# Cross-attention stack: results kept in PSUM, media attention by head parity, earlier K/V weights, new orders

### What does this kernel compute?

```python
# layer 0, gated memory read: x [32,64,256], memory = ctx [32,64,128]
m = memory @ W_mem.T; attn = softmax(x @ m.T / 16); c = attn @ m
x = rmsnorm(x + sigmoid([x, c] @ W_gate.T + b) * c) * w
# layer 1: two experts v/l, chosen by token; 16 heads of 16, then a cross attention of 16 heads of 8
n = rms(x) * w_in; q, k, v = split(where(vm, n @ v_qkv, n @ l_qkv))
x += where(vm, a @ v_dense, a @ l_dense)       # a = causal softmax attention with rotary q, k
x += softmax(cq @ ck.T / sqrt(8)) @ cv @ cdense
n = rms(x) * w_post
x += where(vm, silu(n @ v_gate) * (n @ v_up) @ v_down, silu(n @ l_gate) * (n @ l_up) @ l_down)
# layers 2 and 3, "media": 16 heads of 64, k, v = split(ctx @ Wkv)
x += tanh(attn_gate) * (softmax(ln(x) @ Wq @ k.T / 8, masked) @ v) @ Wo
x += tanh(ff_gate) * gelu(ln(x) @ W1) @ W2
```

### Which lines change?

Scores, the gate-up product, the gelu results and the scaled norm rows are changed in their PSUM bank, where a copy in SBUF was worked on; the banks are drained later. The media attention goes by head parity: of a pair of heads, the even ones are on the first 64 partitions and the odd ones on the last 64, and a product uses 64 partitions with no zeros beside. Keys and values of layers 2 and 3 have buffers of their own. The softmax scale is put into the queries. Layer-1 rows are scaled twice by ScalarE (share of either expert times the norm), where VectorE multiplied by masks along columns; layer-2 and -3 rows and several high f16 parts move from VectorE to ScalarE. Layer 3's K/V weights are loaded fourth among the weight loads, into the place of layer 2's last part, and that part comes last. The written orders of all engines and the table of banks are new. Not shown: the layer-1 attention by the same parity, spreading of its keys from PSUM, the setup of the shares, the orders, the table.

```diff
-        WKV = wB
-        W4 = KV4_N + SHIFT * CHUNK
+        WKV = {2: wB[:, WM_K:WM_Q], 3: wB[:, WM_2:WM_N]}
+        W4 = SHIFT * CHUNK
...
+        KMt = {n: tiles(f"km{n}", [P, PR, NB, S]) for n in (2, 3)}
+        VMt = {n: tiles(f"vm{n}", [P, NB, PR // 2, 2, HDM]) for n in (2, 3)}
...
+            parts = [(wA[:, a:z], A["w1"][:, a:z], done) for (a, z), done in zip(W1_PARTS, s_w1)]
+            a, z = WM_PARTS[0]
+            parts[1:1] = [(wB[:, a:z], A["w2"][:, a:z], s_wm[0][0])]
+            parts[3:3] = [(WKV[3], A["w3"][:, a:z], s_wm[1][0])]
+            parts += [(wB[:, a:z], A["w2"][:, a:z], done) for (a, z), done in zip(WM_PARTS[1:-1], s_wm[0][1:-1])]
+            for to, src, done in parts:
+                sp.dma_start(to, src).then_inc(done, 16)
...
-                    for use in (f"k{c}.2", f"v{c}.2"):
+                    for use in (f"k{c}.3", f"v{c}.3"):
                         n, v, _, _ = counts[use, g]
                         sp.wait_ge(filled[n], v)
-            a, z = WM_PARTS[0]
-            sp.dma_start(WKV[:, a:z], A["w3"][:, a:z]).then_inc(s_wm[1][0], 16)
-            for (a, z), done in zip(WM_PARTS[1:], s_wm[0][1:]):
-                sp.dma_start(wB[:, a:z], A["w2"][:, a:z]).then_inc(done, 16)
+            a, z = WM_PARTS[-1]
+            sp.dma_start(wB[:, a:z], A["w2"][:, a:z]).then_inc(s_wm[0][-1], 16)
...
             def m_v(n, g, c):
                 ps, done = fill(pe, f"v{c}.{n}", g)
                 pe.wait_ge(s_wm[n - 2][0], 16)
-                mm(ps[:], [(cT[g], WKV[:, WM_V + c * 512:WM_V + (c + 1) * 512])]).then_inc(done, 1)
+                for b in range(NB):
+                    for a in range(2):
+                        at = WM_V + a * INNER // 2 + c * D
+                        last = mm(ps[of_sequence(a), b * D:(b + 1) * D], [(cT[g][:, of_sequence(b)], WKV[n][:, at:at + D])])
+                last.then_inc(done, 1)
...
             def m_s(n, g, c):
                 ps, done = fill(pe, f"s{c}.{n}", g)
                 pe.wait_ge(s_set["media"], 1)
-                if n == 2:
-                    read(pe, f"k{c}.{n}", g)
-                else:
-                    pe.wait_ge(sM[g]["k4"], c + 1)
-                read(pe, f"q{c}.{n}", g)
+                for i in range(NC):
+                    read(pe, f"k{i}.{n}", g)
+                    read(pe, f"q{i}.{n}", g)
                 nc.tensor.matmul(heads(ps[:]), bf_masks[:, C_ID:C_ID + P],
-                                 media_bias[:, g, :].unsqueeze(1).broadcast_to([P, NH // NC, S]), start=True, stop=False)
+                                 media_bias[:, g, :].unsqueeze(1).broadcast_to([P, HH, S]), start=True, stop=False)
+                own = of_sequence(c)
+                for r in range(PR):
+                    for b in range(NB):
+                        last = nc.tensor.matmul(ps[of_sequence(b), r * S:(r + 1) * S], Q[g][own, r, of_sequence(b)], KMt[n][g][own, r, b, :],
+                                                start=False, stop=r == PR - 1)
+                last.then_inc(done, 1)
+
+            def m_pT(n, g, c):
+                probs_T(f"t{c}.{n}", f"s{c}.{n}", g, c)
+
+            def m_pv(n, g, c):
+
+                ps, done = fill(pe, f"pv{c}.{n}", g)
+                for i in range(NC):
+                    read(pe, f"v{i}.{n}", g)
+                    read(pe, f"t{i}.{n}", g)
+                own = of_sequence(c)
                 for j in range(NJ):
-                    r = c * NJ + j
                     for b in range(NB):
-                        last = nc.tensor.matmul(ps[of_sequence(b), j * P:(j + 1) * P], Q[g][:, r, of_sequence(b)],
-                                                KM[g][:, r, b].rearrange("p a s -> p (a s)"), start=False, stop=j == NJ - 1)
-                last.then_inc(done, 1)
-
-            def m_pT(n, g, c):
-                probs_T(f"t{c}.{n}", att["media"], g, c, 2 * (n - 2) + c + 1)
-
-            def m_pv(n, g, c):
-
-                ps, done = fill(pe, f"pv{c}.{n}", g)
-                if n == 2:
-                    read(pe, f"v{c}.{n}", g)
-                else:
-                    pe.wait_ge(sM[g]["v4"], c + 1)
-                read(pe, f"t{c}.{n}", g)
-                for j in range(NJ):
-                    r = c * NJ + j
-                    for b in range(NB):
+                        at = j * P + b * S
                         for a in range(2):
-                            own = slice(a * HDM, (a + 1) * HDM)
-                            at = j * P + b * S
-                            last = mm(ps[own, at:at + S], [(VM[g][:, b, r, own], probs(g, r, b))])
+                            last = nc.tensor.matmul(ps[of_sequence(a), at:at + S], VMt[n][g][own, b, j, a, :], PT[a][g][own, at:at + S],
+                                                    start=True, stop=True)
                 last.then_inc(done, 1)
...
+                    act.wait_ge(a["row"], row_step(name, c, layer, "max"))
+                    for h in range(HH):
                         own = slice(h * S, (h + 1) * S)
-                        last = nc.scalar.activation(e[c][g][:, own], ps[:, own], ACT.Exp, scale=scale, bias=mx[c][g][:, 2, h:h + 1],
+                        last = nc.scalar.activation(ps[:, own], ps[:, own], ACT.Exp, bias=mx[c][g][:, 0, h:h + 1],
                                                     accum_out=mx[c][g][:, 1, h:h + 1])
-                    last.then_inc(done, 1)
+                    last.then_inc(a["exp"], 1)
                 else:
-                    read(act, use, g)
-                    nc.scalar.activation(e[c][g][:], e[c][g][:], ACT.Exp, scale=scale).then_inc(a[g]["exp"], 1)
+                    act.wait_ge(a["row"], row_step(name, c, layer, "shift"))
+                    nc.scalar.activation(ps[:], ps[:], ACT.Exp).then_inc(a["exp"], 1)
...
             def l1_rows(g, at):
-                act.wait_ge(s1[g]["r"], at + 1)
-                nc.scalar.activation(xn[g], x[g], ACT.Copy, scale=stats[g][:, 9:10]).then_inc(s1[g]["xn"], 1)
+                if at == 1:
+                    act.wait_ge(s1[g]["r"], at + 1)
+                    nc.scalar.activation(xn[g][:, 0:D], x[g], ACT.Copy, scale=stats[g][:, 9:10]).then_inc(s1[g]["xn"], 1)
+                else:
+                    act.wait_ge(s1[g]["rr"], at // 2 + 1)
+                    nc.scalar.activation(xn[g][:, 0:D], x[g], ACT.Copy, scale=stats[g][:, 10:11])
+                    nc.scalar.activation(xn[g][:, D:2 * D], x[g], ACT.Copy, scale=stats[g][:, 11:12]).then_inc(s1[g]["xn"], 1)
...
             def m_k(n, g, c):
-                act.wait_ge(s_set["zeros"], 2)
                 ps, done = full(act, f"k{c}.{n}", g)
-                if n == 2:
-                    for a in range(2):
-                        own = slice(a * HDM, (a + 1) * HDM)
-                        last = copy(KM[g][own, c * NJ:(c + 1) * NJ, :, a, :], ps[own, :].rearrange("p (r b s) -> p r b s", b=NB, s=S))
-                else:
-                    last = copy(K4[g][:, c * NJ * P:(c + 1) * NJ * P], ps[:])
-                last.then_inc(done, 1)
+                copy(KMt[n][g][:, c * NJ:(c + 1) * NJ].rearrange("p r b s -> p (r b s)"), ps[:]).then_inc(done, 1)
 
             def m_v(n, g, c):
-                act.wait_ge(s_set["zeros"], 3)
                 ps, done = full(act, f"v{c}.{n}", g)
-                for b in range(NB):
-                    v = ps[of_sequence(b), :].rearrange("p (r a d) -> p r a d", a=2, d=HDM)
-                    for a in range(2):
-                        rows, r = of_sequence(a), slice(c * NJ, (c + 1) * NJ)
-                        if n == 2:
-                            dst = VM[g][rows, b, r, a * HDM:(a + 1) * HDM]
-                        else:
-                            dst = V4[g][rows, :].rearrange("p (b r d) -> p b r d", b=NB, d=HDM)[:, b, r, :]
-                        last = copy(dst, v[:, :, a, :])
-                last.then_inc(done, 1)
+                copy(VMt[n][g][:, :, 2 * c:2 * c + 2].rearrange("p b j a d -> p b (j a d)"), ps[:].rearrange("p (b i) -> p b i", b=NB)).then_inc(done, 1)
+
+            def m_rows(n, g, i):
+                act.wait_ge(sM[g]["nb"], 2 * (n - 2) + i + 1)
+                nc.scalar.activation(xn[g][:, 0:D], x[g], ACT.Identity, scale=stats[g][:, 9:10], bias=stats[g][:, 10:11]).then_inc(sM[g]["xn"], 1)
+
+            def m_y(use, n, g, at):
+                act.wait_ge(sM[g]["y"], at)
+                ps, _ = full(act, use, g)
+                copy(ym16[g][:, 0].rearrange("p k t -> p (k t)"), ps[:, 0:D]).then_inc(sM[g]["yhi"], 1)
...
-                ps, done = full(act, f"w1{c}.{n}", g)
-                nc.scalar.activation(e[c][g][:], ps[:], ACT.Gelu)
-
-                nc.scalar.activation(hm16[g][:, 0, c * NJ:(c + 1) * NJ, :].rearrange("p f t -> p (f t)"), ps[:], ACT.Gelu).then_inc(done, 1)
+                ps, _ = full(act, f"w1{c}.{n}", g)
+                nc.scalar.activation(hm16[g][:, 0, c * NJ:(c + 1) * NJ, :].rearrange("p f t -> p (f t)"), ps[:], ACT.Gelu)
```

(149 more changed lines are left out.)

842 lines of the change are left out of this document (411 added, 431 removed), and 49 rows, old and new, of the table BANK_USES.

### What did one profiled run look like?

How to read it: one execution, slowest core, us unless ns; L and a number is a source line. 1 busy time by engine, 2 the same in 40 slices (tenths; PEclk the granted TensorE clock), 3 DMA queues, 4 the chain that set the end, 5 groups by cost and what they waited for, 6 DMA issues and landing times.

```text
span 208.9 us, 4593 instructions; the slowest of 8 cores (204.8 to 208.9 us)
## 1 busy us (share of the span) xinstructions
PE 170.0 (81%) x1772; PEld 130.5 (62%) x1772; DVE 139.0 (67%) x281; ACT 114.5 (55%) x342; POOL 110.4 (53%) x104
## 2 busy tenths in 40 slices
PE   0999988969797962899599978887659699889694
PEld 0778866535284530897198766675548488677693
DVE  0053389798887838837775779858784878847641
ACT  2327794268489996667301129664354346783440
POOL 8900367947797469678910149978653663001100
PEclk9999999987999999589999999999988889999999
DMA  6999996000999200000000199400000000000001
GB/s 118 293 338 322 346 343 222 0 0 2 293 285 345 88 0 0 0 3 3 0 0 5 24 300 309 177 3 2 0 0 3 0 3 0 3 0 3 0 3 50
DMA packets 4052, 20.30 MB, mean 97 GB/s; under 512 B 576, under 2 KB 1472, under 8 KB 2112
## 3 DMA queue, kind: packets, MB, share of 16 engines
q1 hardware_dynamic: 4032, 20.02, 30.0%
HBM read 19.75 MB, written 0.26 MB: 96 GB/s over the span
## 4 chain that ended last, share of the span: by engine, by line
PE 43%; DVE 25%; ACT 16%; DMA 5%; issue 5%; POOL 4%; SPq 0%; POOLq 0%; ACTq 0%; DVEq 0%
PE bank_C L363 11%; PE bank_A L363 9%; PE bank_D L363 9%; PE bank_B L363 8%; ACT e L918 5%; DMA wB<-in_w 3%; DVE e L1334 3%; ACT wA L848 3%; DMA cst<-in_constants 2%; DVE pT L1398 2%; POOL stats L1584 2%; ACT km L848 2%; DVE y L1411 2%; DVE k L1371 1%; DVE mx L1316 1%
## 5 line engine op out<-in xcount | busy, mean ns | idle before, releaser
L1620 POOL TENSOR_TENSOR wA<-wA 128x512 f16<-128x512 f32 x34 | 41.6, 1237 | 14.5 <-DVE wA L1394 9.6
L1584 POOL TENSOR_TENSOR stats<-stats,neghalf 128x1 f32<-128x1 f32 x16 | 9.0, 565 | 43.1 <-DVE stats L1204 42.5
L1620 POOL TENSOR_TENSOR wB<-wB 128x512 f16<-128x512 f32 x16 | 19.3, 1234 | 3.2 <-ACT wB L848 3.2
L1394 DVE CAST wA<-wA 128x512 f16<-128x512 f32 x18 | 13.2, 762 | 2.8 <-POOL wA L1620 2.8
L848 ACT ACTIVATE wA<-wA 128x512 f16<-128x512 f32 x16 | 9.8, 630 | 9.4 <-POOL wA L1620 5.6
L1334 DVE TENSOR_TENSOR e<-e,mx 128x512 f32<-128x512 f32 x16 | 14.2, 887 | 0.5
L1589 POOL TENSOR_SCALAR stats<-stats 128x1 f32<-128x1 f32 x8 | 2.4, 302 | 19.7 <-ACT pT L864 19.7
L848 ACT ACTIVATE wB<-wB 128x512 f16<-128x512 f32 x16 | 9.8, 631 | 3.6 <-POOL wB L1620 3.6
L363 PE MATMUL bank_A<-k,wA 128*128 128x128 f16 x96 | 8.1, 266 | 4.2 <-DVE k L1371 4.2
L363 PEld LDWEIGHTS bank_A<-k,wA 128*128 128x128 f16 x96 | 7.8, 123 | 4.5 <-issue 4.5
L1398 DVE TENSOR_SCALAR pT<-x,stats 128x256 f32<-128x256 f32 x8 | 6.5, 810 | 5.3 <-POOL stats L1584 5.3
(11 more groups left out here) (314 smaller groups left out, 498.3 us busy)
## 6 DMA issues: line engine op xcount, KB each, us to landing
wA<-in_w SPq DMA_DIRECT2D x7, 1024.0 KB, 15.3
wB<-in_w SPq DMA_DIRECT2D x6, 1024.0 KB, 12.3
wA<-in_w SPq DMA_DIRECT2D x2, 1536.0 KB, 20.5
wA<-in_w SPq DMA_DIRECT2D x1, 768.0 KB, 15.7
w<-in_w_gate SPq DMA_DIRECT2D x1, 512.0 KB, 5.6
par<-in_params SPq DMA_DIRECT2D x1, 269.0 KB, 6.4
xT<-in_x_T SPq DMA_DIRECT2D x1, 256.0 KB, 4.3
x<-in_x_rows SPq DMA_DIRECT2D x1, 256.0 KB, 6.6
```

The costliest lines, as they stand in the source:

```text
L1394: nc.vector.tensor_copy(split_parts(n, i)[0], loaded_chunk(n, i)).then_inc(s_high[n], 1)
L1584: nc.gpsimd.tensor_tensor(stats[g][:, 9:10], stats[g][:, 8:9], neghalf[:], ALU.pow).then_inc(sems["r"], 1)
L1620: nc.gpsimd.tensor_tensor(lo, loaded_chunk(n, i), hi, ALU.subtract).then_inc(s_split[n], 1)
```

### How long did it take before?

| | |
|---|---|
| time before, median of 3 runs | 213.1 us (212.04 to 214.2) |
| profiled execution, slowest of 8 cores | span 208.9 us (cores 204.8 to 208.9) |
| TensorE busy | 170.0 us, 81% of the span |
| VectorE busy | 139.0 us, 67% |
| ScalarE busy | 114.5 us, 55% |
| GpSimd busy | 110.4 us, 53% |
| chain that ended last, by engine | PE 43%, DVE 25%, ACT 16%, DMA 5%, issue 5%, POOL 4% |

### What was predicted before the run?

The bound was taken to change by stage: TensorE busy 170 of 209 us, ScalarE full between 60 and 80 us, the chain passing through TensorE, VectorE and ScalarE. Savings of 20 us, less 2 us, gave 195 us, range 186 to 204.

### Faster or slower?

Change in run time: -7.0%.

The kernel after takes 196.9 us (median of 4 executions, 196.44 to 197.49) where the kernel before took 213.7 us beside it: the medians differ by 16.7 us. The ratio taken over the executions compared is 0.930, 95% interval 0.922 to 0.938. The profiled execution has a span of 194.7 us against 208.9 us. In some executions one core or one die ran at a lower clock than the rest; comparisons of times leave these out, while the profile of an experiment can be of one of them.

What follows compares the result with a forecast made beforehand.

Steps and rivals of the forecast that it cites:

- six terms: Savings claimed on the chain: early weights 6, spreading 3, V copies 4, rows 2.5, softmax 2.5, casts 2 us; 20 us together.
- The wait for layer 3's K/V weights, 6 of 6.8 us: At 50 us: the 6.8 us wait leaves the chain, as these weights no longer wait for layer 2's use; 6 us.
- One V copy instead of four, 4 us: Where ScalarE is full (60 to 80 us): each V result is evicted by one copy instead of four; 4 us.
- GpSimd's spreading, 3 us: At 138 us: spreading of layer 3's values, 2.1 us, and the product behind it leave the chain; 3 us.
- The softmax multiply from a bank and the scale step, 2.5 us: Softmax: multiply reads PSUM (692 against 887 ns), and half the scores' 0.47 us scale step goes; 2.5 us.
- Rows and casts to ScalarE, 4.5 us together: Normalised rows, 1.1 us each on VectorE, move to ScalarE: 2.5 us over four norms; casts moving there give 2 us.
- Two microseconds taken back for longer-held banks and more pieces: Added V pieces, layer-1 transposes and row scalings, ScalarE copies, banks held until the softmax multiply: 2 us back.
- the strongest counter-case of the forecast: Every stage: TensorE stalls for held banks, ScalarE becomes last in both media layers; 216 us; slower by over 1%: 0.04.

Runs made afterwards that it cites:

- the V copies: Kernel before, TensorE writing layers 2 and 3's V results by head parity, so ScalarE takes one copy (layer 3) or two (layer 2) for four: ratio 1.003.
- the two with later first casts: Kernel before with V copies, early load, and first three gate-up weight casts moved behind first rotary steps (VectorE) and first key spread (GpSimd): ratio 1.021.
- VectorE's relief: Kernel before, old orders: scores worked on in banks, scale in queries, layer-2/3 rows and high f16 parts on ScalarE, gate-up low parts one step later: ratio 1.039.

### Why was the prediction right, and where its steps weren't?

The forecast was 195 us with a range of 186 to 204 us, and faster with a chance of 0.92; 196.9 us lies in it. The direction and the time were right, but the time was reached by adding six terms, and the runs show that the terms don't add. In what follows, "the median core" is the median of the cores' times, 207.4 us before and 193.3 us after, and ratios are of the slowest core's time to the kernel before.

**What caused the gain.** TensorE was busy 170.0 us before and 173.0 us after; what shrank is its idle time, from 38.9 to 21.7 us, and the part of it that VectorE ended fell from 23.1 to 3.3 us. That is the main cause: VectorE's work no longer stands before TensorE's products, most of all in layer 1. With VectorE's work put back and the new orders kept (results in SBUF, casts and rows on VectorE), it ended 13.5 us of TensorE's idle time again, the ratio was 0.959 instead of 0.930, and the median core lost 8.3 of its 14.1 us. The new orders need other lightened work as well: with V results in four copies and layer 2's K results in two the ratio was 0.986, with some 16 us of GpSimd work put back 0.976. And no part that was tried brings a clear gain in the old order: the early load gave 0.9945 with a median core 2.2 us slower, the V copies 1.003, the two with later first casts 1.021, VectorE's relief 1.039. What the new orders bring with all the old work wasn't tried, and neither the early load nor the parity layout was undone in the new kernel. So how the gain is shared between the orders and the lighter work stays open; that it needs both is argued from these runs.

**The wait for layer 3's K/V weights, 6 of 6.8 us.** This step failed. The chain led through the transfer, but TensorE waited 1.1 us for it. With the early load alone the slowest core was 0.55% faster, 1.2 us, and the median core 2.2 us slower. A piece on the chain can be the last of several that end nearly together; taking it away uncovers the next.

**One V copy instead of four, 4 us.** Mis-sized, and not a fixed price: 0 us in the old order, where ScalarE had 4.5 us less to do, and 11.9 us on the median core when these copies, with layer 2's K copies, are put back in the new one and give ScalarE 10.3 us more work. The new order leaves ScalarE no room there, and a pause of TensorE costs twice: 7.1 us more idle time and 5.9 us of longer products at a lower granted clock.

**GpSimd's spreading, 3 us.** Mis-sized: put back as a load, at the place that I gave it in GpSimd's order, it costs 11.3 us on the median core, because the norms' inverse roots stand behind it and rows wait for them. The prediction counted the 2.1 us piece on the chain "and the product behind it". The chain of before has no product there, but this queue (start, length, what):

```profile
138.01 2.12 POOL vm L1641 x2
140.13 1.12 POOL wA L1620
...
141.92 0.56 POOL stats L1584
142.51 1.12 DVE pT L1398
```

These are the spreading, a weight's low part, an inverse root and the row that waits for it.

**The softmax multiply from a bank and the scale step, 2.5 us.** The direction was right, but the 887 ns that the prediction compared with 692 ns are a mean: the median of the 16 multiplies was 692 ns before too, and the longest took 1.70 us. From a bank all take 691 or 692 ns. All results put back in SBUF cost 2.5 us on the median core. That it equals the forecast is in part luck, as this run also undid the gate-up, gelu and norm results and left the scale step out. The Trainium skill, "SBUF — State Buffer", section "Who interferes with whom", says that a two-input VectorE operation reading both from SBUF contends with GpSimd's reads. The rows agree: the multiply at 131.80 us took 1.71 us while GpSimd spread keys and values beside it, and the one at 185.70 us, with GpSimd idle, 0.70 us.

**Rows and casts to ScalarE, 4.5 us together.** Undone in the new kernel, the one execution that can be compared has its median core 2.3 us later, too little to settle. Together with the results in SBUF it is 8.3 us, where the two alone make 4.8 us: delays that were hidden singly aren't hidden together.

**Two microseconds taken back for longer-held banks and more pieces.** TensorE's busy time rose 3.0 us. No wait for a bank stands among TensorE's largest, so the strongest counter-case of the forecast, stalls for a free bank, didn't come. What was missed is layer 3, which takes 4.0 us longer than before, with two exponentials by head in a row, 2.08 us of idle TensorE and a clock of 0.66 behind it. Only the traces show this; it wasn't undone.

The sum came out near because errors of opposite sign met, the 6 us of the early load against the larger prices of the copies and the spreading, and not because each term was sized well.

### What carries over to other kernels?

In a kernel whose four engines run in written orders, read a gain off TensorE's idle time and what ended it, not off the length of pieces on the chain: here 6.8 us of chain were 1.1 us of wait. Look at the spread of a duration before taking its mean for a price: 887 ns on average had a median of 692 ns. Lighter work and the order belong to one change: moving 24 us off VectorE without a new order made this kernel 3.9% slower, with ScalarE's new rows waiting 12.1 us for GpSimd. And undoing one part of a tightly ordered kernel measures what that order can't bear, not what the part would bring by itself; try it both ways before giving it a price.

### What did the runs show of the hardware?

- A pause of TensorE costs more than its length. With four copies in place of one it idled 7.1 us more in layer 1 and the same products took 5.9 us longer, at a granted clock of 0.66 to 0.95 in windows of 10 us.
- Splitting the media products by head parity over the partitions changed TensorE's time little: a group of 32 values products took 1.08 us before with 128 partitions and two such groups took 1.9 us after with 64 partitions each, though the second begins on the other half.
- While layer 3's weights load (about 200 to 340 GB/s), TensorE stops within a group of the new 64-partition products for no release that the profile shows: 1.47 us before 115.08 and 1.38 us before 123.01 on the slowest core, and 0.6 to 3.7 us at the second place on every core. The kernel before, which loads weights at up to 309 GB/s in the same layer, has no such stop. In twelve such stops over the eight cores, all that last over 0.3 us, TensorE begins again 1.2 to 1.6 us after a 16 KB packet of the instruction queue has landed (at 121.43 us for the one that ends at 123.01); in the five runs made from the kernel after it is 1.0 to 1.6 us. That points to instructions that arrive late beside the weights; no run moved the load to test it.
- VectorE's cast of 512 columns SBUF to SBUF, unchanged, took 762 ns on average in the kernel before and 580 ns after, with a median of 0.42 us in both and a longest of 2.13 and 1.30 us. GpSimd's share of the span doesn't set this: with its 16 us of work added in layers 2 and 3, where none of these casts stands, the mean was 577 ns.
